# A GRU phase on one core: statistics, normalisation and gathers one round ahead, two operations on other engines, another timetable

## The chip, the core and the metric

The kernel runs on one core of a Trainium2 chip. The metric is the device time in microseconds of one execution of the whole program, lower is better; the verdict compares medians of runs of the kernel before and of the changed one on the same chip.

## The reference

A graph network on 50000 nodes with 128 features and 12500 edges, in four residual blocks with a layer norm ahead of each. The change touches the GRU block and the start of the next, for those nodes that have an edge. With `x` the state, `h = relu(layernorm(x))`, and `neigh1`, `neigh2` the weighted means of h over the edges in either direction:

```
hn  = concat([neigh1 @ W1.T, neigh2 @ W2.T])
gi  = hn @ w_ih.T + b_ih;   gh = h @ w_hh.T + b_hh
r, z = sigmoid(gi + gh)                 (first two thirds)
n   = tanh(gi_n + r * gh_n)
x   = x + n + z * (h - n)
h5  = relu(layernorm(x))
node_hidden = h5 @ W_node + b_node      (then scaled by a batch norm)
message     = gate * filt * node_hidden (gathered per edge)
```

The kernel computes in f32; the products of W1, W2 and w_ih are folded into `wfwd` and `wrev` at the start, sigmoids are written as tanh of half the argument.

## The kernel before, in words

The program is a chain of phases, each a block in which all engines run, with a barrier behind it. `phase_gru` is one of them. It handles the 12800 edge slots as 100 tiles of 128 partitions; each tile has two rows per partition (its source node and its destination node), both resident in SBUF in `c.state`. Four lanes (`FEW`) work at the same time. A lane has its own buffers and two PSUM banks, `left` for the source side and `right` for the destination side, and handles tiles lane, lane + 4, lane + 8 and so on, in 25 rounds.

The order of the work on every engine is written out by `rounds`. `STAGES` is a list of slots; lane l is shifted by l quarters of the list; each engine's program is a walk through the slots, and at each it issues the stages that are its own. A slot sets nothing but the order on an engine. What makes engines meet are semaphores, one set per lane: `count(names, j, name)` is the value that the counter of an engine has when it has finished `name` of round j.

One tile goes through these steps, before the change:

- `load` (GpSimd, three gathers by an index: `into` side 0, `out` sides 0 and 1; SyncE, two direct loads: `into` side 1, `filt`), when the turns of the lane's tile before are done.
- `norm1` on VectorE: batch-norm statistics (L1485) and their aggregation (L1491) of the state; `rstd1` on GpSimd: the power -1/2 (L1495); `h` on VectorE: two `tensor_scalar` (L1510), without relu.
- `turn h` on TensorE (L1542): six transposes, h and `into` to the left bank, `out` to the right; `hT` on ScalarE: three copies out of PSUM (L2071 with relu, L2072, L2074 into `outT`).
- `gates src`, `gates dst` on TensorE: each a bias matmul in bf16 (L2109) and three f32 products of 384 columns (L2110, L2111, L2113), into left and right. Each f32 product is two instructions.
- `rz` on ScalarE (L2079), `n in` on VectorE (L2027, L2031), `n` on ScalarE (L2083).
- `mix` on GpSimd: n + x (L1990); `norm2` on VectorE: h - n with relu of h in the same instruction (L2037), z times it (L2040), the new state (L2044), and the second statistics; `rstd2` on GpSimd; `h5` on VectorE (L1510).
- `turn h5` and `node` on TensorE: two transposes into left, then per side a bias matmul (L2125) and a product (L2126) into right; `h5T` on ScalarE between them (L2087).
- `own` on VectorE: adds a shift and multiplies with `filt` (L2060, L2062); `store` on SyncE (L2005, L2006).

A lane's next tile may be turned when its message is done, since own reads the right bank.

Of the kernel before, what the change touches and what calls it, by code (L numbers as in the profile page):

```python
# [64 lines left out]
def rounds(eng, stages, mine, n, lanes=LANES, unrolled=False, extra=0):  # L65
# [6 lines left out]

    def one(j, now=lanes, before=lanes):
        for slot in range(k):
            for l in range(lanes):
                s = slot - late[l]
                if s >= 0 and l < now and stages[s] in mine:
                    mine[stages[s]](l, j)
                elif s < 0 and l < before and stages[s + k] in mine:
                    mine[stages[s + k]](l, j - 1)  # L80

    one(0, before=0)
    one(1)
    if unrolled:
        for j in range(2, n):
            one(j)
    else:
        with eng.Fori(2, n) as j:
            one(j)
    one(n, now=extra)  # L90
# [1371 lines left out]
class Norm:  # L1462
# [3 lines left out]
    def __init__(self, w, p, u):  # L1466
        self.nc, self.p, self.u = w.nc, p, u
        self.stats = w.sb("stats", [p, u, 9])
        self.mv = w.sb("mv", [p, u, 2])
        self.root = w.sb("root", [p, u])  # L1470
        self.rstd = w.sb("rstd", [p, u])
        self.shift = w.sb("shift", [p, u])
        self.pause = w.one("pause", [p, 1])
# [53 lines left out]
def index_of(rec, t, f):  # L1527

    return rec[:, t, f:f + 1]
# [417 lines left out]
def phase_gru(nc, c, d):  # L1947


    DV = ["stats1", "mean1", "h", "r hn src", "r hn dst", "n in src", "n in dst", "h - n", "z mix", "x", "stats2", "mean2",  # L1950
          "h5", "own", "message"]
    PO = ["rstd1", "n + x1", "rstd2"]
    AC = ["hT", "intoT", "outT", "rz src", "rz dst", "n", "h5T"]
    PE = ["turn h", "turn out", "gates src", "gates dst", "turn h5", "node"]
    STAGES = ["load", "", "norm1", "rstd1", "h", "turn h", "hT", "gates src", "", "gates dst", "", "rz", "n in", "n", "",
              "mix", "norm2", "rstd2", "h5", "turn h5", "h5T", "node", "", "own", "store"]
    with ExitStack() as ctx:
# [7 lines left out]
        norm = Norm(w, P, 2)  # L1965
        left, right = w.banks("left"), w.banks("right")
        loaded, gathered, stored = w.sems("loaded"), w.sems("gathered"), w.sems("stored")
        pe_done, act_done, dve_done, pool_done = w.sems("pe_done"), w.sems("act_done"), w.sems("dve_done"), w.sems("pool_done")
        with nc.Block() as block:
            @block.gpsimd  # L1970
            def _(pool):
                def load(l, j):
                    if again(j):
# [345 lines left out]
```

## Time and profile before

| what | us |
|---|---|
| median of 3 runs | 4675.18 |
| lowest and highest of them | 4672.23 and 8797.91 |
| profiled execution | 4681.21 |
| its span, from the first to the last instruction | 4679.1 |
| GRU phase, in the profile | 3175.3 to 3951 |

The page gives busy shares over the whole span, TensorE 74%, VectorE 65%, GpSimd 59%, ScalarE 47%, and the same in 40 slices. The GRU phase lies in slices 28 to 34 of those, and has other shares than the whole. A time in the rows below is counted from the span's start. In the timeline each row has the start, the duration, the engine, the line, what it writes and reads, the count, and in brackets the idle time ahead of it with what ended it. Instructions overlap at their ends, so the distance between two starts is the pace, and the duration the time until a result is there.

### The profile page before, as it was taken

To read this page: it belongs to the slowest core of one execution; us is meant where nothing else is said; L and a number is where in the kernel's file an instruction comes from. 1 tells how busy PE (TensorE), PEld (TensorE's weight loads), DVE (VectorE), ACT (ScalarE), POOL (GpSimd) and SP (SyncE) were. 2 spreads that over 40 slices of the span, in tenths; PEclk is the share of its full clock that TensorE was granted. 3 is DMA by queue.
4 is the path that set the end of the run, shared out by engine and by line. 5 is a ranking of instruction groups with operands and counts; after the bars stand their busy time and mean duration, and the time that the engine had idled before them with its cause. 6 is when DMAs were issued, how large, how long until landed. Compare 5 with 4: busy or idle time off the path is not lost. (4 is left out here: it accounts for less than half of the span.)

```text
span 4679.1 us, 74940 instructions
## 1 busy us (share of the span) xinstructions
PE 3451.4 (74%) x14875; PEld 2154.3 (46%) x14875; DVE 3026.8 (65%) x13808; ACT 2178.3 (47%) x6059; POOL 2747.0 (59%) x2728
## 2 busy tenths in 40 slices
PE   4887999999999767657564023598999997367752
PEld 2443666666666455546453022344555554333332
DVE  4886888888888578544465752136777776166741
ACT  2555999999999522324233761222333332212210
POOL 2003888888888467244250524656777776777766
PEclk9998999999999756668697565558999998555555
DMA  1000111111111256578796665322323332433332
GB/s 24 0 0 22 45 48 46 46 43 48 46 46 46 37 132 151 143 133 148 164 191 178 136 161 139 91 78 61 70 69 71 67 71 69 119 88 94 93 104 75
DMA packets 575794, 396.84 MB, mean 85 GB/s; under 512 B 137628, under 2 KB 526655, under 8 KB 575622
## 3 DMA queue, kind: packets, MB, share of 16 engines
q1 hardware_dynamic: 461878, 271.93, 20.7%
q0 software_dynamic: 60944, 97.02, 13.1%
q10 hardware_dynamic: 52800, 26.22, 1.9%
q14 instruction: 140, 1.15, 0.1%
q8 instruction: 32, 0.52, 0.0%
HBM read 237.48 MB, written 159.56 MB: 85 GB/s over the span
## 5 line engine op out<-in xcount | busy, mean ns | idle before, releaser
L1495 POOL TENSOR_TENSOR dense_rstd<-dense_mv,power 125x4 f32<-125x4 f32 x400 | 420.6, 1053 | 471.3 <-DVE dense_mv L1491 468.7
L1517 ACT ACTIVATE dense_h<-dense_x,dense_shift,dense_rstd 125x128 f32<-125x128 f32 x1600 | 657.9, 489 | 49.4 <-DVE dense_shift L1504 49.4
L619 POOL DMA_INDIRECT layer_near<-into,rec_by_dst x200 | 202.8, 1014 | 339.0 <-POOLq L62 222.3
L1485 DVE BATCH_NORM_STATS2 dense_stats<-dense_x 125x6 f32<-125x128 f32 x1600 | 348.8, 280 | 13.4 <-DMA dense_x<-x 2.7
L619 POOL DMA_INDIRECT dense_near<-starts,entry x200 | 227.6, 1138 | 47.6 <-issue 44.2
L619 POOL DMA_INDIRECT enter_x<-x,rec_by_dst x200 | 199.9, 999 | 86.8 <-issue 57.3
L390 PE MATMUL dense_bank<-ident,dense_h 125*128 125x125 f32 x1600 | 229.1, 275 | 26.5 <-ACT dense_h L1517 25.0
L619 POOL DMA_INDIRECT filter_near<-from,rec_by_dst x200 | 206.3, 1032 | 64.0 <-issue 60.7
L1495 POOL TENSOR_TENSOR gru_rstd<-gru_mv,power 128x2 f32<-128x2 f32 x200 | 162.5, 813 | 135.2 <-DVE gru_mv L1491 135.2
L619 POOL DMA_INDIRECT gru_out<-from,rec_by_dst x200 | 199.4, 997 | 60.9 <-issue 60.9
L390 PEld LDWEIGHTS dense_bank<-ident,dense_h 125*128 125x128 f32 x1600 | 188.4, 143 | 86.5 <-issue 50.3
L427 PE MATMUL dense_bank<-dense_gT,whhT 128*128 128x500 f32 x400 | 212.4, 613 | 13.8 <-ACT dense_r L491 6.7
L619 POOL DMA_INDIRECT join_near<-into,rec_by_dst x100 | 99.8, 998 | 192.9 <-PEq L1801 106.6
L1761 ACT ACTIVATE layer_hT<-layer_bank 128x256 f32<-128x256 f32 x200 | 76.8, 384 | 286.7 <-PE layer_bank L1542 285.3
L1095 PE MATMUL fwd_bank<-fwd_msg,fwd_equal 128*128 128x128 f32 x200 | 33.2, 334 | 218.8 <-DVE fwd_equal L1082 218.6
L2079 ACT ACTIVATE gru_rz<-gru_right 128x256 f32<-128x256 f32 x100 | 38.4, 384 | 319.9 <-PE gru_right L2113 319.9
L1740 DVE TENSOR_TENSOR layer_s<-layer_near,state 128x256 f32<-128x256 f32 x200 | 85.0, 425 | 151.7 <-DMA layer_near<-into 98.6
L1542 PE MATMUL layer_bank<-ident,layer_s 128*128 128x128 f32 x400 | 95.6, 326 | 113.9 <-DVE layer_s L1740 112.1
L619 POOL DMA_INDIRECT rev_msg<-reverse,rec_by_src x100 | 100.0, 1000 | 134.4 <-POOLq L62 104.2
L817 PE MATMUL order_work<-order_history,order_onloTf 128*128 128x391 f32 x400 | 172.3, 512 | 8.3 <-issue 8.3
L1491 DVE BATCH_NORM_AGGREGATE dense_mv<-dense_stats 125x2 f32<-125x9 f32 x1600 | 158.7, 161 | 17.1
L1548 PE MATMUL enter_bank<-wrT,enter_hT 128*128 128x256 f32 x200 | 113.8, 669 | 44.9 <-ACT enter_hT L1653 44.5
(380 smaller groups left out, 10705.9 us busy)
## 6 DMA issues: line engine op xcount, KB each, us to landing
dense_x<-x SPq DMA_DIRECT2D x100, 224.0 KB
out<-dense_y SPq DMA_DIRECT2D x100, 224.0 KB
sum_msg<-message SPq DMA_DIRECT2D x75, 256.0 KB
into<-sum_sums ACTq DMA_DIRECT2D x75, 256.0 KB, 2.9
kept<-enter_x SPq DMA_DIRECT2D x100, 128.0 KB
layer_near<-into SPq DMA_DIRECT2D x200, 64.0 KB
message<-layer_message SPq DMA_DIRECT2D x200, 64.0 KB, 4.8
layer_x<-kept SPq DMA_DIRECT2D x100, 128.0 KB
```

Source lines behind the costliest of these rows:

```text
L390: last = pe.transpose(bank[l][:, i * ND:(i + 1) * ND], src[l][:, i, :], c.ident[0:ND, 0:ND])
L427: pe.matmul(bank[l][:, 0:GROUP], c.whhT[:, g, :], gT[l][:, :], start=True, stop=True).then_inc(pe_done[l], 1)
L619: return pool.indirect_dma_start(out=out, out_offset=None, in_=table, in_offset=bass.IndirectOffsetOnAxis(ap=index, axis=0), bounds_check= ...
L817: pe.matmul(work[l][:, 0:NHI], onloTf[l][:, :], history[l][:, :], start=True, stop=False)
L1485: last = v.bn_stats(self.stats[l][:, i, 0:6], src[:, i, :])
L1491: last = v.bn_aggr(self.mv[l][:, i, :], self.stats[l][:, i, :])
L1495: return pool.tensor_tensor(self.rstd[l][:, :], self.mv[l][:, :, 1], c.power[0:self.p, 0:self.u], ALU.pow)
L1517: last = self.nc.scalar.activation(out[l][:, i, :], src[:, i, :], ACT.Relu, bias=self.shift[l][:, i:i + 1], scale=self.rstd[l][:, i:i + 1])
L1542: last = pe.transpose(out[:, i * P:(i + 1) * P], src[l][:, i, :], c.ident[:, :])
L1548: pe.matmul(bank[:, 0:2 * D], hT[:, 0:P], both, start=True, stop=True)
L1740: nc.vector.tensor_tensor(s[l][:, :, :], near[l][:, :, :], pair(c.state, at(l, j)), ALU.add).then_inc(dve_done[l], 1)
L1761: nc.scalar.activation(hT[l][:, :], bank[l][:, 0:2 * P], ACT.Relu).then_inc(act_done[l], 1)
```

## The change

`rounds` takes a list `ahead` of stages that run one round early: each is called for all lanes once at the start, and from then on for round j + 1 where other stages are called for j. In `phase_gru` the first statistics, `rstd1`, the first shift, the normalisation into `h`, the three gathers and the load of `into` are ahead. The filter load is its own stage and is not.

- ScalarE normalises: `apply1` and `apply2` each issue a tiny copy on `act_pause` and two activations with relu, scale and bias (`norm.apply`). For that VectorE makes a `shift` per norm (`norm.move`, 128x2), and no longer issues L1510. The relu leaves the copies.
- n + x moves from GpSimd to VectorE, and h - n becomes a plain `tensor_tensor`.
- There are two `Norm` objects with their own buffers, and separate counters for what runs ahead.
- In `node` one bias matmul over both sides takes the place of two.
- The gathers become three stages, each at its own slot, and the timetable has 250 slots in place of 25.

```diff
+def call(stage, l, j):
+    if stage not in ahead: mine[stage](l, j)
+    elif not isinstance(j, int) or j + 1 < n: mine[stage](l, j + 1)
...
+    for stage in ahead:
+        if stage in mine:
+            for l in range(lanes):
+                mine[stage](l, 0)
...
-    STAGES = ["load", "", "norm1", "rstd1", "h", "turn h", "hT", "gates src", "", "gates dst", "", "rz", "n in", "n", "",
-              "mix", "norm2", "rstd2", "h5", "turn h5", "h5T", "node", "", "own", "store"]
+    STAGES = timetable(250, {"load2": 6, "loads": 13, "turn h": 19, "hT": 23, "load1": 44, "gates src": 50, "gates dst": 88,
...
+    AHEAD = ["norm1", "rstd1", "load0", "load1", "load2", "loads", "h", "h act"]
...
-                def mix(l, j):
-                    pool.wait_ge(act_done[l], count(AC, j, "n"))
-                    if again(j):
-                        pool.wait_ge(dve_done[l], count(DV, j - 1, "x"))
-                    pool.tensor_tensor(both[l][:, :, :], n[l][:, :, :], pair(c.state, FEW * j + l), ALU.add).then_inc(pool_done[l], 1)
...
+                def load_filter(l, j):
+                    if again(j):
                         sp.wait_ge(dve_done[l], count(DV, j - 1, "message"))
...
+                    sp.dma_start(filt[l][:, 0, :], tile_rows(d["filter"], at(l, j))).then_inc(filter_loaded[l], 16)
...
-                    norm.apply_here(h, pair(c.state, FEW * j + l), l).then_inc(dve_done[l], 1)
+                def shift1(l, j):
+                    dve.wait_ge(rstd1_made[l], j + 1)
+                    norm1.move(l).then_inc(front_done[l], 1)
...
-                    nc.vector.scalar_tensor_tensor(apart[l][:, :, :], h[l][:, :, :], 0.0, n[l][:, :, :], ALU.max, ALU.subtract)\
-                        .then_inc(dve_done[l], 1)
+                    nc.vector.tensor_tensor(apart[l][:, :, :], h[l][:, :, :], n[l][:, :, :], ALU.subtract).then_inc(dve_done[l], 1)
+                    nc.vector.tensor_tensor(both[l][:, :, :], n[l][:, :, :], pair(c.state, at(l, j)), ALU.add).then_inc(dve_done[l], 1)
...
+                def apply1(l, j):
+                    act.wait_ge(front_done[l], count(FRONT, j, "shift1"))
+                    if again(j):
+                        act.wait_ge(dve_done[l], count(DV, j - 1, "h - n"))
...
+                    nc.scalar.activation(act_pause[:, 1 + 2 * l:2 + 2 * l], act_pause[:, 0:1], ACT.Copy)
+                    norm1.apply(h, pair(c.state, at(l, j)), l).then_inc(h_made[l], 1)
+                def apply2(l, j):
+                    act.wait_ge(dve_done[l], count(DV, j, "shift2"))
+                    nc.scalar.activation(act_pause[:, 2 + 2 * l:3 + 2 * l], act_pause[:, 0:1], ACT.Copy)
+                    norm2.apply(h5, pair(c.state, at(l, j)), l).then_inc(act_done[l], 1)
...
+                    pe.matmul(right[l][:, 0:2 * D], c.ones3[:, :], bc(c.bias3[:, B_NODE_MSG, :], 2), start=True, stop=False)
                     for i in range(2):
-                        o = right[l][:, i * D:(i + 1) * D]
-                        pe.matmul(o, c.ones3[:, :], c.bias3[:, B_NODE_MSG, :], start=True, stop=False)
-                        last = pe.matmul(o, hT[l][:, i * P:(i + 1) * P], c.wnode[:, :], start=False, stop=True)
+                        last = pe.matmul(right[l][:, i * D:(i + 1) * D], hT[l][:, i * P:(i + 1) * P], c.wnode[:, :], start=False, stop=i == 1)
```

What this does to the order is best seen in the engines' programs. TensorE before, one tile's worth of its program in the full rounds of the phase: the first four rows are the turns (h, into and out of one tile, h5 of another), then gates src, node and gates dst.

```order
L1542 MATMUL gru_left<-ident,gru_h 128x128 x2
L1542 MATMUL gru_left<-ident,gru_into 128x128 x2
L1542 MATMUL gru_right<-ident,gru_out 128x128 x2
L1542 MATMUL gru_left<-ident,gru_h 128x128 x2
L2109 MATMUL gru_left<-bias,ones 128x512
...
L2113 MATMUL gru_left<-wrev,gru_outT 128x384
L2125 MATMUL gru_right<-bias,ones 128x128
L2126 MATMUL gru_right<-wnode,gru_hT 128x128
...
L2109 MATMUL gru_right<-bias,ones 128x512
...
L2113 MATMUL gru_right<-wrev,gru_outT 128x384
```

TensorE after, the same stretch (L1557 is the transpose, L2149 to L2153 the gates, L2163 and L2165 the node):

```order
L1557 MATMUL gru_left<-ident,gru_h 128x128 x2
L1557 MATMUL gru_left<-ident,gru_into 128x128 x2
L1557 MATMUL gru_right<-ident,gru_out 128x128 x2
L1557 MATMUL gru_left<-ident,gru_h 128x128 x2
L2149 MATMUL gru_right<-bias,ones 128x512
...
L2153 MATMUL gru_right<-wrev,gru_outT 128x384
L2163 MATMUL gru_right<-bias,ones 128x256
L2165 MATMUL gru_right<-wnode,gru_hT 128x128 x2
L2149 MATMUL gru_left<-bias,ones 128x512
...
L2153 MATMUL gru_left<-wrev,gru_outT 128x384
```

The two gates have changed places: behind the turns stand the destination gates of the tile turned one period ago, and the source gates of the tile just turned come last. In the node one bias row has gone.

GpSimd at the start of the phase, before (L619 is a gather, L1495 the power):

```order
L1970 UNCONDITIONAL_BRANCH
L619 DMA gru_into<-into,rec_by_dst 128x128
L619 DMA gru_out<-from,rec_by_dst 128x128 x2
L1495 TENSOR_TENSOR gru_rstd<-gru_mv,power 128x2
```

and after (L634 is the gather, L1510 the power), with the first full round behind it:

```order
L1993 UNCONDITIONAL_BRANCH
L1510 TENSOR_TENSOR gru_first_rstd<-gru_first_mv,power 128x2 x4
L634 DMA gru_into<-into,rec_by_dst 128x128 x4
L634 DMA gru_out<-from,rec_by_dst 128x128 x12
L634 DMA gru_into<-into,rec_by_dst 128x128
L634 DMA gru_out<-from,rec_by_dst 128x128
L1510 TENSOR_TENSOR gru_first_rstd<-gru_first_mv,power 128x2
L1510 TENSOR_TENSOR gru_second_rstd<-gru_second_mv,power 128x2
```

Before, three gathers stand ahead of the first turn. After, four powers and nine gathers do: the third gather of tile 0 is the fifth of the twelve in one row.

VectorE, one tile's worth, after (L2083 and L2085 are own and message, L1519 the shifts):

```order
L2061 TENSOR_TENSOR gru_apart<-gru_h,gru_n 128x256
L2062 TENSOR_TENSOR gru_both<-gru_n,state 128x256
...
L1519 SCALAR_TENSOR_TENSOR gru_first_shift<-gru_first_mv,gru_first_rstd 128x2
L2083 TENSOR_TENSOR gru_own<-gru_right,bias 128x256
L2085 TENSOR_TENSOR gru_message<-gru_right,gru_filt 128x128
L1519 SCALAR_TENSOR_TENSOR gru_second_shift<-gru_second_mv,gru_second_rstd 128x2
```

Own and message now stand between the second moments and the second shift, which is where L1510 stood twice, on either side of them.

## Rows read from the trace of the kernel before

**Rows 1.** Stretches (us; busy us and count of each engine, clock, DMA share, GB/s).
```profile
3198.00:3933.00 735.00, 677.77 (x2716) 388.89 (x2715) 554.02 (x2329) 232.00 (x679) 521.70 (x582) 1.00 0.31 69
```

**Rows 2.** Timeline, TensorE's own rows over one period and the next turn.
```profile
3501.32 0.38 PE L1542 MATMUL gru_left<-ident,gru_h 128*128 128x128 f32 x2
...
3501.98 0.38 PE L1542 MATMUL gru_left<-ident,gru_h 128*128 128x128 f32 x2
...
3502.95 0.38 PE L2109 MATMUL gru_left<-bias,ones 3*128 3x512 bf16 x1 [0.59 <-ACT gru_outT L2074]
...
3504.66 0.81 PE L2113 MATMUL gru_left<-wrev,gru_outT 128*128 128x384 f32 x2
...
3505.40 0.22 PE L2125 MATMUL gru_right<-bias,ones 3*128 3x128 bf16 x1
...
3505.55 0.49 PE L2126 MATMUL gru_right<-wnode,gru_hT 128*128 128x128 f32 x2
...
3505.97 0.23 PE L2125 MATMUL gru_right<-bias,ones 3*128 3x128 bf16 x1
...
3506.55 0.38 PE L2109 MATMUL gru_right<-bias,ones 3*128 3x512 bf16 x1
...
3508.26 0.81 PE L2113 MATMUL gru_right<-wrev,gru_outT 128*128 128x384 f32 x2
...
3508.90 0.38 PE L1542 MATMUL gru_left<-ident,gru_h 128*128 128x128 f32 x2
```

**Rows 3.** Timeline of the join phase, ScalarE's normalisation and a tiny activation.
```profile
2650.92 0.88 ACT L1517 ACTIVATE join_h<-state,join_shift,join_rstd 128x128 f32 x2 [0.30 <-DVE join_shift L1504]
2651.70 0.19 ACT L1498 ACTIVATE join_root<-join_mv 128x2 f32<-128x2 f32 x1
```

**Rows 4.** Groups of instructions, 3200 to 3940 (busy us, mean ns | idle before, releaser).
```profile
L1495 POOL TENSOR_TENSOR gru_rstd<-gru_mv,power 128x2 f32<-128x2 f32 x195 | 158.8, 814 | 132.3 <-DVE gru_mv L1491 132.3
...
L2037 DVE SCALAR_TENSOR_TENSOR gru_apart<-gru_h,gru_n 128x256 f32<-128x256 f32 x98 | 96.8, 987 | 0.5 <-ACT gru_n L2083 0.5
...
L1990 POOL TENSOR_TENSOR gru_both<-gru_n,state 128x256 f32<-128x256 f32 x98 | 72.0, 734 | 8.5 <-ACT gru_n L2083 4.3
...
L2040 DVE SCALAR_TENSOR_TENSOR gru_u<-gru_rz,gru_apart 128x256 f32<-128x256 f32 x98 | 42.4, 433 | 3.4
...
L2109 PE MATMUL gru_left<-bias,ones 3*128 3x512 bf16 x98 | 37.6, 384 | 57.8 <-ACT gru_outT L2074 57.8
```

**Rows 5.** Timeline, VectorE behind the node, and what it does next.
```profile
3506.82 0.42 DVE L2060 TENSOR_TENSOR gru_own<-gru_right,bias 128x256 f32<-128x256 f32 x1
...
3507.17 0.28 DVE L2062 TENSOR_TENSOR gru_message<-gru_right,gru_filt 128x128 f32<-128x128 f32 x1
...
3507.36 0.59 DVE L1510 TENSOR_SCALAR gru_h<-state,gru_mv,gru_rstd 128x128 f32 x2
```

**Rows 6.** Landing: the keys of the next phase (timeline), and the page's DMA issues.
```profile
3954.69 2.26 SPq L1246 DMA_DIRECT2D nodes_keys<-key_rows  x5
...
3957.66 2.45 DVE L1283 TENSOR_SCALAR nodes_equal<-nodes_keys,key_by_src 128x128 f32<-128x128 uint16 x12 [6.79 <-DMA nodes_keys<-key_rows]
...
message<-layer_message SPq DMA_DIRECT2D x200, 64.0 KB, 4.8
```

**Rows 7.** Timeline, start of the phase.
```profile
3178.59 1.00 POOL L619 DMA_INDIRECT gru_out<-from,rec_by_dst  x1 [0.30 <-issue]
...
3181.93 0.66 PE L1542 MATMUL gru_left<-ident,gru_h 128*128 128x128 f32 x2 [10.15 <-DMA gru_out<-from,rec_by_dst]
...
3184.04 0.60 PE L2109 MATMUL gru_left<-bias,ones 3*128 3x512 bf16 x1 [0.60 <-ACT gru_outT L2074]
...
3188.72 0.60 PE L2109 MATMUL gru_right<-bias,ones 3*128 3x512 bf16 x1
```

**Rows 8.** Timeline, the last tile's turn and the phase's last message.
```profile
3933.38 0.38 PE L1542 MATMUL gru_left<-ident,gru_h 128*128 128x128 f32 x2
...
3950.60 0.28 DVE L2062 TENSOR_TENSOR gru_message<-gru_right,gru_filt 128x128 f32<-128x128 f32 x1
```

More of the change, by code:

```diff
@@ L76, in one @@
                 s = slot - late[l]
[L77 to L80, printed above, removed]
+                if s >= 0 and l < now:
+                    call(stages[s], l, j)
+                elif s < 0 and l < before:
+                    call(stages[s + k], l, j - 1)
+    for stage in ahead:
+        if stage in mine:
+            for l in range(lanes):
+                mine[stage](l, 0)
     one(0, before=0)
     one(1)
+    full = n - 1 if ahead else n
     if unrolled:
-        for j in range(2, n):
+        for j in range(2, full):
             one(j)
     else:
-        with eng.Fori(2, n) as j:
+        with eng.Fori(2, full) as j:
             one(j)
+    if ahead:
+        one(n - 1)
     one(n, now=extra)
@@ new lines, in rstd1, with rstd2 @@
+                def rstd1(l, j):
+                    pool.wait_ge(front_done[l], count(FRONT, j, "mean1"))
+                    if again(j):
+                        pool.wait_ge(h_made[l], j)
+                    norm1.power(pool, c, l).then_inc(rstd1_made[l], 1)
+                def rstd2(l, j):
+                    pool.wait_ge(dve_done[l], count(DV, j, "mean2"))
+                    norm2.power(pool, c, l).then_inc(rstd2_made[l], 1)
+                rounds(pool, STAGES, {"load0": load(into, 0, "into", R_SRC_IN), "load1": load(out, 0, "from", R_SRC_OUT),
+                                      "load2": load(out, 1, "from", R_DST_OUT), "rstd1": rstd1, "rstd2": rstd2}, n_rounds, FEW,
+                       unrolled=True, ahead=AHEAD)
@@ L2009, in _ @@
+                    sp.dma_start(tile_rows(d["reverse"], at(l, j)), message[l][:, 0, :]).then_inc(stored[l], 16)
+                rounds(sp, STAGES, {"loads": load, "filt": load_filter, "store": store}, n_rounds, FEW, ahead=AHEAD)
                 for l in range(FEW):
-                    sp.wait_ge(stored[l], 32 * TILES // FEW)
+                    sp.wait_ge(stored[l], 32 * n_rounds)
             @block.vector
             def _(dve):
-                def norm1(l, j):
-                    norm.moments(dve, l, pair(c.state, FEW * j + l), dve_done, lambda s: count(DV, j, s + "1"))
@@ L2017, in apply1, with moments1 @@
[L2017 to L2021 removed]
+                def moments1(l, j):
+                    norm1.moments(dve, l, pair(c.state, at(l, j)), front_done, lambda s: count(FRONT, j, s + "1"))
+                def shift1(l, j):
+                    dve.wait_ge(rstd1_made[l], j + 1)
+                    norm1.move(l).then_inc(front_done[l], 1)
```

113 lines of the change are left out of this document (59 added, 54 removed).

## The prediction, as it was put on record before the changed kernel ran

> **What bounds the phase now.** I read the stretch table first. From 3198 to 3933 us TensorE is busy 677.77 of 735 us at a granted clock of 1.00 (2.4 GHz), VectorE 554.02, GpSimd 521.70, ScalarE 232.00 [rows 1]. So the GRU phase belongs to TensorE, and the question is what keeps TensorE from its last tenth. The timeline of one period shows it: the turn of a tile starts at 3501.32 and the next tile's at 3508.90, so a tile takes 7.58 us, 97 of them in the stretch [rows 1, 2]. Inside, matmul follows matmul except in one place: the turns of h5 start at 3501.98, and the gates' bias matmul starts only at 3502.95, with 0.59 us of it put down to a wait for ScalarE's copy into outT [rows 2]. TensorE turns a tile and wants its gates next; only the h5 turn (0.22) covers ScalarE's three copies. The other engines' waits are harmless as long as TensorE has none.
>
> **The order.** In the new timetable a period on TensorE is: turn tile t+1, turn h5 of t-2, gates dst of t, node of t-2, gates src of t+1. The slots only fix each engine's order; times follow from waits. From a tile's turn to its first gates there are now a turn, an h5 turn, gates dst and a node, some 4.2 us of work; today they are 1.63 apart with the wait in them (3501.32 to 3502.95). So the 0.59 wait goes. What stays at that place is the hand-over from transposes to a bf16 bias matmul: 0.22 for the pair of turns plus 0.10, the amount by which an f32 gate pair takes longer when a bias matmul follows (3504.66 to 3505.40 is 0.74, where it is 0.64 if a turn follows, 3508.26 to 3508.90) [rows 2]. So 0.97 becomes 0.32: -0.65 per tile. The ends: 0.59 if the hand-over from turns keeps all of today's drain, 0.75 if it is free.
>
> **The node.** Before: bias 0.15 (3505.40 to 3505.55), product 0.42 (to 3505.97), and both again, done at 3506.55: 1.15 [rows 2]. After: one bias matmul over the 256 columns, then two products. The second bias matmul goes (0.15 to 0.16), its columns come back (128 at 2.4 GHz, 0.05), and one change between f32 and bf16 goes (0.10). That is -0.20 at best and -0.10 if the products keep 0.42; I take -0.15. The Trainium skill (TensorE: Matmul & The Clock Gate, LDWEIGHTS) has a weight load take its columns over 1.2 GHz, 107 ns for 128, whatever the rows: by that alone the saving would be 0.107 per tile, 4 us less over the phase; no row here shows the load apart.
>
> A TensorE period is then 7.58 - 0.65 - 0.15 = 6.78 us, if nothing else ends last.
>
> **Do the others fit in 6.78?** Per tile, over 97 tiles:
> ScalarE 2.39 now. Added: two normalisations. The same instruction takes 0.78 from the start of a pair to the next operation (2650.92 to 2651.70), 0.88 with its tail, and a tiny activation 0.19 [rows 3]; so 2 x 0.97 = 1.94, in all 4.33.
> VectorE 5.71 now. Two pairs of applications of 0.59 go (-1.18 [rows 5]), two shifts come (0.16 each, an estimate: half an application, which has 128 columns where a shift has 2; +0.32), n + x costs what a two-input operation of its size costs, 0.433 (L2040). h - n is 987 ns on average, over twice z's operation of the same size, and GpSimd's n + x of 734 ns on average runs beside it [rows 4]; with that gone, it should fall to 0.43 (-0.55). Sum 4.73.
> GpSimd 5.38 now, 0.73 goes, 4.65, and with 0.30 of issue before an out gather [rows 7] and less before into about 5.4.
> All fit. The Trainium skill (SBUF — State Buffer, Who interferes with whom) says that a VectorE instruction with two SBUF inputs contends with a GpSimd instruction that reads SBUF, and that the later one fully blocks. For h - n beside n + x the trace agrees. For the power operation, which reads SBUF too, rows decide: L2040 has two SBUF inputs and a mean of 433 ns although 195 powers of 814 ns run in the stretch [rows 4]. By the rule alone up to 0.8 per power could come back on VectorE, 6.3 of 6.78: it is in the rival on the chain.
>
> **In-order waits.** Tightest on the way back to TensorE: node of t-2 ends, own waits for it, the second shift of t-1 is queued behind own on VectorE, ScalarE's normalisation into h5 waits for that shift, and TensorE's turn h5 of t-1 for the normalisation. Own starts 0.27 after the node's stream ends (3506.55 to 3506.82), and 0.54 later VectorE is free again (message 3507.17, its 0.28 overlapping the next) [rows 2, 5]; shift 0.16, pause 0.19, pair 0.88, some 0.1 for semaphores: 2.1 us. TensorE in that time does gates src (2.35) and a turn (0.66): 3.0. Slack 0.9, so the chain costs nothing, and costs one for one beyond. Behind own wait n in and the new norm of the next tile, but VectorE is idle 2.0 of 6.78. On GpSimd, load2 waits for a turn on TensorE with both powers queued behind it; its cycle of 5.4 leaves 1.4 before shift2 is late.
> On SyncE the filter load leaves the start of its tile's round: it now stands behind the load of `into` that waits for the turn of tile t+3, and own of t waits for it. Turn done 0.6, two issues of 0.45 (five in 2.26 [rows 6]), landing L, own 0.54, shift, pause and pair 1.2, less the 0.66 of the turn: the period must be at least L + 2.6, or L + 2.9 with register work before each issue. No landing of these 64 KB is to be seen in this phase. From below: the keys of the next phase are issued from 3954.69 and VectorE starts on them at 3957.66, so at most 3.0; from above: 4.8, the page's median for a 64 KB store [rows 6]. I take 3.0, the nearer row in kind (a load, light traffic): 5.6 to 5.9 is under 6.78, hidden.
>
> **The start.** Before, GpSimd gathers tile 0 first, the third gather starts at 3178.59, and the first turn waits for it until 3181.93 [rows 7], 2.3 after the gather's end. After, GpSimd does four powers first (its first instruction today is at 3176.0, two pitches of 1.30 earlier; the moments it then waits for are worth some 0.7, an estimate; four times 0.814: 3180.0), then all four load0, four load1, and load2 of tile 0 is the ninth gather: 3180.0 + 8 x 1.30 = 3190.4, + 1.0 + 2.3 = 3193.7. First turn +11.8 us. From the first turn to the fifth: before 31.3 (counted back from the last, 3933.38 less 95 x 7.58 = 3213.3); after 2.1 for the copies, 4.7 at the lower clock (3184.04 to 3188.72 [rows 7]), then gates and turns back to back: 0.66, 3.0 (the clock recovers in it), 2.35, 0.66, 2.45, 2.35, 0.66, 0.3, 2.45, 1.0, 2.35, together 25.0. -6.3.
>
> **The middle.** 95 periods from turn 4 to turn 99: 95 x (-0.80) = -76.0.
>
> **The end.** Before, the last turn starts at 3933.38 and the last message at 3950.60 (ends 3950.88): 17.5 [rows 8]. After, the turn 0.66, h5 turn 0.3, gates dst of 98, node of 96, gates src of 99, an h5 turn and gates dst of 99: 9.5 to the last gates, then own of 97 and shift of 98 (1.9), n in 0.9, n 0.5, mixing and moments 2.5, power 0.8, shift and pair 1.3, turn, copy, node and own at the lower clock 3.8: 11.7. Sum 21.2: +3.7.
>
> **Sum.** 11.8 - 6.3 - 76.0 + 3.7 = -66.8. The profiled execution took 4681.21 (span 4679.1), so it becomes 4614.4; it stands 6 us above the median of 4675.18, which becomes 4608. Nothing outside the phase changes. Bounds: a period of 6.89 (0.59 and 0.10) gives 4619; 6.63 (0.75 and 0.20) gives 4594.
>
> **The rivals.**
> 1. Chain late. If the way node - own - shift - h5 - turn takes more than the 0.9 of slack longer (the contention rule's 0.8 on VectorE, register work ahead of ScalarE's dynamic operands), TensorE waits at turn h5. Each 0.1 beyond costs 9.5 us: with 0.3, 4637; with 0.6, 4665. For it: ScalarE has most added and stands in-order behind a shift. Against it: 0.9 is a lot beside operations of 0.16 to 0.9.
> 2. Filter load late, and the phase slower. If a load lands 4.8 us after issue, the period is 7.4 to 7.7; at 5.5, 8.1 to 8.4. From a period of about 7.48 on, the ramp's and the end's +9.2 outweighs the gain: 4675 + 9 + 95 x (P - 7.58), so 4733 at P = 8.1. It decides from L = 4.6 to 4.9. For it: the page's 4.8. Against it: 3.0 in the only load seen from a standstill, DMA at 0.31 of its share [rows 1].
> 3. It doesn't do what it says: the wait reappears before another matmul (gates dst waits on the same outT count, which should be long past) and only the +9.2 remains: 4684. No row speaks for it; the orders of the five engines fit together.
> 4. More than 2% gained: needs a period under 6.5, i.e. gate matmuls faster than their 2.35; at clock 1.00 no row offers that.
>
> **Chances.** Forecast 0.75 (4594 to 4622), chain late 0.14 (4622 to 4672), filter load late 0.06, of which slower 0.04, wait that reappears 0.03, over 2% gained 0.02. The range must leave at most 2 in 10 out: 4594 to 4645 holds the forecast's own and more than half of the chain's. 2% is 93.5 us, about what a measurement of this kernel can tell from no change: under 4581.7 or over 4768.7. Faster by that 0.02, slower 0.02 (a filter load beyond 5.7 us), within 0.96.
>
> **What would show it.** Right: the L2109 row's counterpart waiting for outT has under 5 us in place of 57.8 [rows 4]; turns 6.7 to 6.9 apart; h - n near 0.43 us; first turn some 18 us after the phase's first instruction; ScalarE near 4.3 us per tile. Wrong: TensorE waiting for ScalarE's h5 (rival 1); VectorE's own or message waiting for a DMA of filt (rival 2); h - n or the mixing at 0.8 beside the powers; GpSimd's shift late behind gathers.

## The result and the profile after

The changed kernel takes 4592.6 us (median of 4 runs, 4590.88 to 4594.32) where the kernel before takes 4673.45: a ratio of 0.9827, 95% interval 0.9807 to 0.9846. The 4673.45 is the median of three runs, since the fourth, of 8797.91, was in a slow state and is left out of the ratio. That is 80.9 us less, 1.7%, whose interval lies clear of no change and which stays inside the 2% of the forecast "within 2%". It is 15 us faster than forecast, and 1.4 us below the lower end of the range. The profiled execution took 4593.95 us, its span is 4592.2.

In the profile the GRU phase lasts from 3170.46 to 3862.44, 692.0 us, where it was 775.6 (3175.30 to 3950.88): -83.6. The phases ahead of it took 4.8 less in this profile, those behind it 1.5 more; the change touches neither.

The stretch table over the full rounds; the columns are those of [rows 1].
```profile
3215.00:3850.00 635.00, 635.00 (x2587) 368.66 (x2586) 435.04 (x2188) 388.10 (x1242) 416.15 (x466) 1.00 0.35 78
```
The profile shows no idle time on TensorE any more: 635.00 of 635, at the clock it had before (1.00). That is not the same as no time to gain: the pauses of 0.10 us that are the subject below are counted as busy. The other engines have shares of 0.61 to 0.69. The timeline of one period, TensorE's rows and those of the chain that leads back to it (some of TensorE's product rows are left out):
```profile
3501.15 0.28 PE L2163 MATMUL gru_right<-bias,ones 3*128 3x256 bf16 x1
...
3501.36 0.71 PE L2165 MATMUL gru_right<-wnode,gru_hT 128*128 128x128 f32 x4
...
3502.00 0.39 PE L2149 MATMUL gru_left<-bias,ones 3*128 3x512 bf16 x1
3502.29 0.42 DVE L2083 TENSOR_TENSOR gru_own<-gru_right,bias 128x256 f32<-128x256 f32 x1 [1.53 <-PE gru_right L2165]
...
3502.83 0.16 DVE L1519 SCALAR_TENSOR_TENSOR gru_second_shift<-gru_second_mv,gru_second_rstd 128x2 f32<-128x2 f32 x1
...
3503.02 0.20 ACT L2105 ACTIVATE gru_act_pause<-gru_act_pause 128x1 f32<-128x1 f32 x1 [0.53 <-DVE gru_second_shift L1519]
...
3503.15 0.88 ACT L1532 ACTIVATE gru_h<-state,gru_second_shift,gru_second_rstd 128x128 f32 x2
...
3504.36 0.38 PE L1557 MATMUL gru_left<-ident,gru_h 128*128 128x128 f32 x2
...
3505.01 0.38 PE L1557 MATMUL gru_left<-ident,gru_h 128*128 128x128 f32 x2
...
3505.33 0.39 PE L2149 MATMUL gru_right<-bias,ones 3*128 3x512 bf16 x1
...
3507.78 0.28 PE L2163 MATMUL gru_right<-bias,ones 3*128 3x256 bf16 x1
...
3510.98 0.38 PE L1557 MATMUL gru_left<-ident,gru_h 128*128 128x128 f32 x2
```
Four readings, each against [rows 2]. The turn of a tile starts at 3504.36 and the next at 3510.98: a period of 6.62 us, where it was 7.58. Behind the turns of h5 (3505.01) the gates' bias matmul comes after 0.32 (3505.33) without a wait; that was 0.97 with 0.59 of wait. The node takes 0.85 (3501.15 to 3502.00), where it took 1.15. And the chain from the node back to TensorE ends with h5 at 3504.03 (3503.15 plus 0.88), 0.98 ahead of the turn that reads it (3505.01).

-0.65 and -0.30 are -0.95, and 7.58 less that is 6.63: with these two steps the whole period is explained to 0.01.

The groups of the changed operations over the same stretch (idle time before each, and what ended it, behind the bar):
```profile
L1510 POOL TENSOR_TENSOR gru_first_rstd<-gru_first_mv,power 128x2 f32<-128x2 f32 x94 | 68.6, 730 | 5.1 <-DVE gru_first_mv L1506 3.1
...
L2083 DVE TENSOR_TENSOR gru_own<-gru_right,bias 128x256 f32<-128x256 f32 x96 | 40.8, 425 | 138.0 <-PE gru_right L2165 138.0
L2062 DVE TENSOR_TENSOR gru_both<-gru_n,state 128x256 f32<-128x256 f32 x96 | 40.2, 419 | 0.0
L2064 DVE SCALAR_TENSOR_TENSOR gru_u<-gru_rz,gru_apart 128x256 f32<-128x256 f32 x96 | 40.2, 419 | 0.0
...
L2149 PE MATMUL gru_left<-bias,ones 3*128 3x512 bf16 x96 | 36.9, 385 | 0.0
...
L2061 DVE TENSOR_TENSOR gru_apart<-gru_h,gru_n 128x256 f32<-128x256 f32 x96 | 36.7, 382 | 1.4 <-ACT gru_n L2122 1.4
```
h - n takes 382 ns on average, where it took 987 [rows 4], and the bias matmul of the source gates has no idle time before it, where it had 57.8 us. VectorE waits for the node (138.0 us before own) and never for a DMA: the filter load is in time.

**Where the time of the phase went**, in the four parts of the prediction's sum:

| part | forecast | measured | from |
|---|---|---|---|
| phase start to first turn | +11.8 | +11.5 | 18.16 after (3188.62), 6.63 before |
| first turn to fifth | -6.3 | -7.1 | 24.24 after (to 3212.86), 31.35 before (to 3213.28) |
| 95 periods | -76.0 | -90.7 | 629.4 after (to 3842.23), 720.1 before (to 3933.38) |
| last full turn to phase end | +3.7 | +2.7 | 20.2 after, 17.5 before |
| sum | -66.8 | -83.6 | |

Three parts lie within 1.0 us of the forecast. The miss is in the middle, 14.7 of 16.8. The start of the changed kernel, from the timeline:
```profile
3170.46 36.73 SPq L2022 DMA_DIRECT2D gru_into<-into  x8
...
3171.87 2.73 POOL L1510 TENSOR_TENSOR gru_first_rstd<-gru_first_mv,power 128x2 f32<-128x2 f32 x4 [15.04 <-DVE gru_first_mv L1506]
...
3185.27 1.00 POOL L634 DMA_INDIRECT gru_out<-from,rec_by_dst  x1 [0.30 <-issue]
...
3188.62 0.66 PE L1557 MATMUL gru_left<-ident,gru_h 128*128 128x128 f32 x2 [21.68 <-DMA gru_out<-from,rec_by_dst]
```
GpSimd does four powers and then twelve gathers one after the other; the third gather of the first tile is the ninth of them, from 3185.27, and the first turn waits for it, 2.35 after its end.

### The profile page after: what moved, and what is told of

The parts are those of the page before. It is cut to its first block and busy times, and to the rows that moved or that the text cites. A ratio compares the mean times of both kernels' runs of the same rounds, so it can differ in the third digit from the quotient of the medians.

```text
span 4592.2 us, 75436 instructions
## 1 busy us (share of the span) xinstructions
PE 3408.2 (74%) x14775; PEld 2130.4 (46%) x14775; DVE 2915.0 (63%) x13717; ACT 2345.0 (51%) x6659; POOL 2658.3 (58%) x2628
## 5 line engine op out<-in xcount | busy, mean ns | idle before, releaser
L1510 POOL TENSOR_TENSOR dense_rstd<-dense_mv,power 125x4 f32<-125x4 f32 x400 | 420.4, 1053 | 470.4 <-DVE dense_mv L1506 467.7
L634 POOL DMA_INDIRECT layer_near<-into,rec_by_dst x200 | 203.3, 1017 | 341.7 <-POOLq L62 227.4
L634 POOL DMA_INDIRECT gru_out<-from,rec_by_dst x200 | 207.0, 1035 | 177.3 <-PE gru_right L1557 153.7
L634 POOL DMA_INDIRECT dense_near<-starts,entry x200 | 227.9, 1139 | 47.7 <-issue 44.3
L634 POOL DMA_INDIRECT enter_x<-x,rec_by_dst x200 | 200.0, 1000 | 86.8 <-issue 57.0
L634 POOL DMA_INDIRECT filter_near<-from,rec_by_dst x200 | 208.2, 1041 | 64.0 <-issue 60.7
L634 POOL DMA_INDIRECT join_near<-into,rec_by_dst x100 | 99.4, 994 | 189.8 <-PEq L1816 105.1
L1557 PE MATMUL layer_bank<-ident,layer_s 128*128 128x128 f32 x400 | 95.4, 326 | 114.7 <-DVE layer_s L1755 113.4
L634 POOL DMA_INDIRECT rev_msg<-reverse,rec_by_src x100 | 100.1, 1001 | 130.6 <-POOLq L62 100.4
L791 ACT ACTIVATE order_onloT<-order_work 128x128 bf16<-128x128 bf16 x200 | 55.4, 277 | 175.5 <-PE order_work L817 175.4
L1563 PE MATMUL layer_bank<-wrT,layer_hT 128*128 128x256 f32 x400 | 143.7, 446 | 0.6
```

What stands on the lines that cost most here:

```text
L634: return pool.indirect_dma_start(out=out, out_offset=None, in_=table, in_offset=bass.IndirectOffsetOnAxis(ap=index, axis=0), bounds_check= ...
L1510: return pool.tensor_tensor(self.rstd[l][:, :], self.mv[l][:, :, 1], c.power[0:self.p, 0:self.u], ALU.pow)
L1557: last = pe.transpose(out[:, i * P:(i + 1) * P], src[l][:, i, :], c.ident[:, :])
L1563: pe.matmul(bank[:, 0:2 * D], hT[:, 0:P], both, start=True, stop=True)
```

## The experiments

Four questions were open: whether the merged node bias is really worth 0.30 per tile and why; what the engine moves are worth; whether the order of the gates and the work ahead are one gain or two; and how much the chain over ScalarE has left. Each ratio is against the kernel before, timed on the same chip; its median was 4695.98 on the first chip (four kernels), 4680.76 on the second (four) and 4695.28 on the third (three). Where an expectation below gives a time in us, it was worked out from 4674 and from 4593 for the changed kernel, and the first chip is slower by 0.5%; so such a time is compared as a ratio: 4645 means 0.9937, and so on.

**One node bias, in the kernel before.**
```diff
 # before_one_node_bias
-for i in range(2):
-    pe.matmul(o, c.ones3, c.bias3[:, B_NODE_MSG, :], start=True, stop=False)
+pe.matmul(right[l][:, 0:2 * D], c.ones3, bc(c.bias3[:, B_NODE_MSG, :], 2), start=True, stop=False)
```


> The kernel before, with one bias matmul over 256 columns in the node in place of two over 128; nothing else. Theory A (each visit of TensorE to a bf16 bias matmul between f32 products costs three times 0.10 us: the way in, the way out, and the second instruction behind it, beside its columns): the node goes from 1.15 to 0.85 us, the time from 4674 to 4645. Rival B (the term as it stood in the prediction, 0.15 per tile): 4660. Rival C (the 0.30 belongs to the new order, where the node follows the destination gates): 4665 to 4674 here.

Measured: 4669.07 us, ratio 0.9937 (0.9919 to 0.9955), -26.9 us. TensorE's timeline in it:
```profile
3504.14 0.28 PE L2123 MATMUL gru_right<-bias,ones 3*128 3x256 bf16 x1
...
3504.34 0.71 PE L2125 MATMUL gru_right<-wnode,gru_hT 128*128 128x128 f32 x4
...
3504.99 0.39 PE L2109 MATMUL gru_right<-bias,ones 3*128 3x512 bf16 x1
```
The node takes 0.85 (3504.14 to 3504.99), the period 7.28, with the wait for outT still 0.59 in each. So 0.30 per tile belongs to this edit alone, also in the old order. By ratio the rivals are out: 4660 would be 0.997 and 4665 or more 0.998, both above the interval.

**Two node biases, in the changed kernel.** The same edit turned round.
```diff
 # after_two_node_biases
-pe.matmul(right[l][:, 0:2 * D], c.ones3, bc(c.bias3[:, B_NODE_MSG, :], 2), start=True, stop=False)
+for i in range(2):
+    pe.matmul(o, c.ones3, c.bias3[:, B_NODE_MSG, :], start=True, stop=False)
```


> The changed kernel with the node's two bias matmuls back. Theory A: period 6.92 in place of 6.62, 4622 us. Rival B: 6.77, 4607 us. If VectorE's or ScalarE's chain set the period instead of TensorE, nothing moves: 4593.

Measured: 4643.71 us, ratio 0.9892 (0.9871 to 0.9913), period 6.93 (turns 3500.72 and 3507.65 in its timeline), node 1.15. Against 0.9827 the edit gives back 0.0065, some 30 us, 0.32 per period. The rival's 4607 would be 0.9857, below the interval. What is left, 52 us under the kernel before, is the order's with the start and the end.

**The node bias beside the gates' bias.** Call it a visit when TensorE goes from f32 products to bf16 and back. If the cost hangs on this visit from f32 products to a bf16 bias matmul, and not on the matmul's columns, then a bias matmul put beside another one should save it again.
```diff
 # after_bias_beside
 def turn5(l, j):
     ...
     turn_pair(pe, c, left[l], h5, l).then_inc(pe_done[l], 1)
+    pe.matmul(right[l][:, 0:2 * D], c.ones3, bc(c.bias3[:, B_NODE_MSG, :], 2), start=True, stop=False)
 def node(l, j):
-    pe.matmul(right[l][:, 0:2 * D], c.ones3, bc(c.bias3[:, B_NODE_MSG, :], 2), start=True, stop=False)
```


> The changed kernel with the node's bias matmul moved up behind the h5 turns, where the bias matmul of the destination gates follows it, so that both are one visit. Theory A: the period falls by 0.30 to 6.32 us, 4563 us. Rival: a bias matmul costs its weight load (0.09 to 0.11 us) wherever it stands, so nothing falls but at most 0.1: 4583 to 4593.

Measured: 4580.91 us, ratio 0.9757 (0.974 to 0.9774), period 6.33. TensorE's timeline in it:
```profile
3501.34 0.28 PE L2160 MATMUL gru_right<-bias,ones 3*128 3x256 bf16 x1
3501.46 0.37 PE L2149 MATMUL gru_right<-bias,ones 3*128 3x512 bf16 x1
...
3503.80 0.61 PE L2165 MATMUL gru_right<-wnode,gru_hT 128*128 128x128 f32 x4
3504.34 0.39 PE L2149 MATMUL gru_left<-bias,ones 3*128 3x512 bf16 x1
```
Its weight loads in the same stretch (PEld is the part of TensorE that loads a matmul's fixed operand, beside the matmuls that run):
```profile
3501.35 0.09 PEld L2149 LDWEIGHTS gru_right<-bias,ones 3*128 3x128 bf16 x1
...
3503.48 0.74 PEld L2165 LDWEIGHTS gru_right<-wnode,gru_hT 128*128 128x128 f32 x4
```
The same matmul with the same 256 columns takes 0.12 here (3501.34 to 3501.46), where it took 0.21 to the first product; the four instructions of the products take 0.54 (3503.80 to 3504.34), where they took 0.64. The third 0.10 is the way in that the gates ahead of the node no longer pay: their last product takes 0.64 (3503.16 to 3503.80), where it took 0.74 (3500.41 to 3501.15). No work went, neither a matmul nor a weight load (27 of each per period in both kernels: 1629 and 1628 in 400 us at 6.62, 1707 and 1706 at 6.33), and the period is 0.29 shorter.

**One visit per period.** All three bias matmuls in one place, ahead of the source gates.
```diff
 # after_one_visit
 def gates(i, bank):
     def go(l, j):
         ...
-        pe.matmul(o[:, :], c.ones3, bias_rows, start=True, stop=False)
+        if i == 0: bias(left[l]); bias(right[l])
 ...
+def node_bias(l, j):                      # slot 174: just ahead of gates src
+    pe.wait_ge(dve_done[l], count(DV, j, "n in dst"))
+    pe.matmul(right[l][:, 0:2 * D], c.ones3, bc(c.bias3[:, B_NODE_MSG, :], 2), start=True, stop=False)
```


> The changed kernel with all three bf16 bias matmuls of a period in one place, ahead of the source gates: the node's of the tile one period on, and both gates' of the tile just turned. Theory A (a visit costs 0.30 us beside its columns): two visits fewer, period 6.02 us, 60 us less than the changed kernel, ratio to before about 0.970. Rival: the other engines bind first (GpSimd 5.2 to 5.4 us per tile with waits in between, the way node - own - shift - h5 - turn), so that TensorE waits again and the period stays above 6.2: ratio 0.975 or more.

Measured: 4542.89 us, ratio 0.9702 (0.9685 to 0.9719), period 6.03. Its timeline:
```profile
3501.06 0.38 PE L1557 MATMUL gru_left<-ident,gru_h 128*128 128x128 f32 x2
...
3504.41 0.28 PE L2174 MATMUL gru_right<-bias,ones 3*128 3x256 bf16 x1
3504.53 0.37 PE L2145 MATMUL gru_left<-bias,ones 3*128 3x512 bf16 x1
3504.75 0.37 PE L2145 MATMUL gru_right<-bias,ones 3*128 3x512 bf16 x1
3505.05 0.91 PE L2155 MATMUL gru_left<-whhT,gru_hT 128*128 128x384 f32 x2
...
3507.09 0.38 PE L1557 MATMUL gru_left<-ident,gru_h 128*128 128x128 f32 x2
```
Four kernels now stand in a row: the same products, and four, three, two and one visits of TensorE to bf16 in a period of 6.93, 6.62, 6.33 and 6.03 us. A visit costs 0.30. At this period the filter load begins to be waited for. From the chain of waits of this kernel between 3300 and 3700, and from its timeline:
```profile
DVE gru_own L2083 <- DMA gru_filt<-filter: 6.6, 13, 0.8
```
```profile
3538.63 0.74 SPq L2027 DMA_DIRECT2D gru_filt<-filter  x1
...
3540.84 0.42 DVE L2083 TENSOR_TENSOR gru_own<-gru_right,bias 128x256 f32<-128x256 f32 x1 [0.44 <-DMA gru_filt<-filter]
```
In these 400 us 13 of some 66 tiles wait, 6.6 us in all, which TensorE doesn't notice (busy 400.00 of 400). From issue to use it is 2.2 us: the first landing of these 64 KB that can be read.

**Normalisations back on VectorE.** n + x stays on VectorE; the order and the rounds ahead stay too.
```diff
 # after_normalise_on_vector
 def shift1(l, j):
     ...
-    norm1.move(l).then_inc(front_done[l], 1)
+    norm1.apply_here(h, pair(c.state, at(l, j)), l).then_inc(front_done[l], 1)
 def shift2(l, j):
     ...
-    norm2.move(l).then_inc(dve_done[l], 1)
+    norm2.apply_here(h5, pair(c.state, at(l, j)), l).then_inc(dve_done[l], 1)
-def apply1(l, j): ...
-def apply2(l, j): ...
```


> The changed kernel's order, round ahead and separate buffers, but the normalisations on VectorE again (two tensor_scalar each, relu in the copies and in h - n), n + x still on VectorE. Theory: TensorE sets the period, VectorE goes from about 4.7 to 5.6 us of 6.62 and the way from own to the h5 turn gets shorter: 4590 to 4598 us. Rival: ScalarE's part is needed for the gain, VectorE's queue makes TensorE wait: 4605 us or more, with waits of TensorE for VectorE's h5.

Measured: 4609.33 us, ratio 0.982 (0.9802 to 0.9839), not to be told from 0.9827. Its stretch table:
```profile
3300.00:3700.00 400.00, 400.00 (x1631) 232.28 (x1629) 326.00 (x1509) 138.06 (x423) 284.08 (x304) 1.00 0.34 79
```
VectorE has 326.00 of 400 where ScalarE has 138.06, and TensorE is never idle. So the move of the normalisation to ScalarE is worth nothing by itself at this period. The 4609.33 us would fall to the rival (4605 or more) if it were read as it stands; on this chip the rival starts at a ratio of 0.985, above the interval.

**The old order of the gates, with everything else of the change.**
```diff
 # after_old_gate_order
-"load1": 44, "gates src": 50, "gates dst": 88,
+"gates src": 26, "load1": 44, "gates dst": 50,
```


> The changed kernel with everything ahead as it is, but TensorE's gates in the order of the kernel before: the source gates of a tile right behind its turn and the h5 turn, the node, the destination gates. Theory (the swap is worth the 0.65 that the hand-over went down by): TensorE waits 0.59 us per tile for outT again, period 7.27, 65 us more than the changed kernel, ratio 0.996 to 0.997. Rival: with statistics and normalisation out of the way ScalarE copies earlier, and most of the wait stays away: ratio under 0.990.

Measured: 4678.94 us, ratio 0.9965 (0.9954 to 0.9975), period 7.28. Its timeline:
```profile
3505.08 0.38 PE L1557 MATMUL gru_left<-ident,gru_h 128*128 128x128 f32 x2
...
3506.05 0.39 PE L2149 MATMUL gru_left<-bias,ones 3*128 3x512 bf16 x1 [0.59 <-ACT gru_outT L2113]
```
The wait is back to the hundredth, with the 0.97 of [rows 2]. The period is that of the kernel before with one node bias (7.28); of the 28.5 us that 95 x 0.30 gives, 16.3 arrive. In its profile the first turn comes 18.2 after the phase's start (6.6 before) and the phase ends 19.7 after the last full turn (17.5 before), 13.8 us together, which take the rest. Work ahead and the engine moves buy nothing without the swap.

**Nothing ahead, with the new order of the gates.** All stages of a tile in one round; the gathers and the first norm stand ahead of the turn.
```diff
 # after_not_ahead
-AHEAD = ["norm1", "rstd1", "load0", "load1", "load2", "loads", "h", "h act"]
+AHEAD = []
-{"load2": 6, "loads": 13, "turn h": 19, ..., "load0": 111, ..., "h act": 243, ...}
+{"load0": 0, "load1": 1, "load2": 2, "loads": 3, "norm1": 4, "rstd1": 6, "h": 8, "h act": 12, "turn h": 19, ...}
```


> The changed kernel with nothing ahead: gathers, loads, statistics, power, shift and normalisation of a tile stand just ahead of its turn in the timetable, the rest of the timetable as it is. Theory: GpSimd issues a tile's gathers only behind the power of the period before, 4.2 us ahead of the next turn, and they take 3.9 plus 2.3 to land; TensorE waits some 2 us or more per tile for gathers, ratio over 1.0. Rival: the order alone carries the gain, ratio 0.983 to 0.985.

Measured: 4943.77 us, ratio 1.0556 (1.0535 to 1.0577). The row in its timeline, and the line of its waits over 3300 to 3700:
```profile
3506.86 0.49 PE L1557 MATMUL gru_left<-ident,gru_h 128*128 128x128 f32 x2 [3.31 <-DMA gru_into<-into]
```
```profile
PE gru_left L1557 <- DMA gru_into<-into: 62.2, 33, 3.3
```
TensorE waits for the loads at 33 turns, 1.9 us each, and 17.8 us more for ScalarE's h. The period is about 10.1 us (turns at 3496.74 and 3506.86), 3.5 more than in the changed kernel. The waits are 2.0 of it. The rest, some 1.5, is TensorE's own work, which takes 8.1 us per tile: the granted clock is 0.86 in these 400 us, in which TensorE is busy for 319.60, where it was 1.00 in the changed kernel. The new timetable needs the round ahead, since the source gates now stand late in a lane's round and what is left of it doesn't cover gathers and norm. This run holds one particular list of slots; that no other list without work ahead would do better is not shown.

**A longer chain over ScalarE.** The pair of normalisations into h5 is made two times and three times; the extra pairs go into buffers that nobody reads, so the kernel does only more work.
```diff
 # after_h5_2, after_h5_3
+for spare in spares:                      # one spare, two spares
+    norm2.apply(spare, pair(c.state, at(l, j)), l)
 norm2.apply(h5, pair(c.state, at(l, j)), l).then_inc(act_done[l], 1)
```


> The changed kernel with the normalisation into h5 made twice in a row (once into a spare buffer), 0.78 to 0.80 us more on the way own - shift - h5 - turn h5. Theory (slack 0.98 by the trace of the changed kernel): no wait, ratio 0.982 to 0.983. Rival (slack under 0.8 once queues shift): ratio 0.985 or more, TensorE waiting for ScalarE's h5.

> The changed kernel with the normalisation into h5 made three times in a row (twice into spare buffers), 1.56 us more on the way own - shift - h5 - turn h5 and on ScalarE's queue. Theory (slack 0.9 to 1.0 us on that way, then one for one): period 7.2, some 55 us more than the changed kernel, ratio 0.994, TensorE waiting for ScalarE's h5. Rival: the slack is larger because all waits slide (VectorE's 1.4 ahead of own): ratio under 0.986.

Measured: with 0.8 more on the chain 4617.57 us, ratio 0.9836 (0.9821 to 0.9851), period 6.63, TensorE busy 400.00 of 400; with 1.6 more 4651.56 us, ratio 0.9931 (0.9912 to 0.995), period 7.28, and TensorE waits:
```profile
3507.54 0.44 PE L1557 MATMUL gru_left<-ident,gru_h 128*128 128x128 f32 x2 [0.44 <-ACT gru_h L1532]
```
0.8 is free and 1.6 costs 0.65 per period, so the slack lies near 0.95, which is what the timeline of the changed kernel shows (0.98) and near the 0.9 forecast. The 0.95 takes it that beyond the slack the chain costs one for one. The first rival's mechanism exists; it was 0.98 away.

**The start lane by lane.** The first round ahead gathers lane 0 first, then does the powers, then the other lanes' gathers, lane after lane.
```diff
 # after_lane_by_lane
-for stage in ahead:
-    for l in range(lanes): mine[stage](l, 0)
+for l in range(lanes):
+    the loads of lane l
+    if l == 0: the other stages ahead, for all lanes
```


> The changed kernel, but at the start the three gathers of lane 0 come first, then statistics and powers of all lanes, then the gathers lane by lane. Theory (the first turn waits for the ninth gather and four powers): first turn 7 us behind the phase's start in place of 18, 11 us less, ratio about 0.980. Rival: tile 1 and 2 then wait for their gathers, and nothing or only some 3 us is left: 0.982.

Measured: 4589.82 us, ratio 0.9802 (0.9781 to 0.9823). The first turn starts at 3182.43, 5.9 after the phase's first gather (3176.49), as in the kernel before, so the 11.5 of the start are an effect of the order in which the gathers are issued. What that is worth the ratios don't settle, since their intervals overlap, but the profiles do: the phase takes 686.5 us (3175.80 to 3862.3) where the changed kernel has 692.0. So 5.5 us of the 11.5 arrive, and the turns behind the first lose the rest. That lies between the theory (11) and the rival (3 or nothing).

**One visit and lane by lane together.** Its edit is the two diffs `after_one_visit` and `after_lane_by_lane`.

> The changed kernel with one visit for all bias matmuls of a period and the gathers lane by lane at the start. Theory: the gains add, 60 us and 10 to 12 us less than the changed kernel, ratio 0.967 to 0.968. Rival: at a period of 6.03 the later lanes' gathers are late at the start, ratio 0.970 as without them.

Measured: 4547.3 us, ratio 0.9684 (0.9671 to 0.9697). This is the version with the lowest ratio, 3.2% under the kernel before and about 1.5% under the changed one (0.9684 over 0.9827). Next to one visit alone (0.9702) the intervals overlap again; in the profiles the phase takes 628.9 us, and 633.0 with one visit alone. Own waits there for the filter load 14 times in 400 us, 10.2 us in all.

## Why the prediction came out as it did

- **What bounds the phase.** TensorE, as argued: it was busy for nine tenths and now is for all of it. That the other engines' load doesn't matter is shown by the run with VectorE at 326 of 400.
- **The order: -0.65.** Forecast and measured to the hundredth, 0.97 to 0.32, and shown to be the swap's by the run with the old order of the gates. Its two edges, 0.59 and 0.75, were not needed.
- **The node: the step that failed.** The mechanism was right as far as it went (a second bias matmul goes, and a change between f32 and bf16 with it), the size was not: I took -0.15, with -0.10 and -0.20 as ends, and it is -0.30. 0.15 x 95 is 14.3 us, of the 14.7 by which the middle was short. The step added up what goes: the second bias matmul's 0.15, one way in of 0.10, less 0.05 for columns that come back. It left one thing out, which the rows of the changed kernel show when TensorE's rows are asked for in narrow stretches; each row is the same group of instructions, in a stretch that ends later:
```profile
3501.36 0.38 PE L2165 MATMUL gru_right<-wnode,gru_hT 128*128 128x128 f32 x1
...
3501.36 0.49 PE L2165 MATMUL gru_right<-wnode,gru_hT 128*128 128x128 f32 x2
...
3501.36 0.60 PE L2165 MATMUL gru_right<-wnode,gru_hT 128*128 128x128 f32 x3
...
3501.36 0.71 PE L2165 MATMUL gru_right<-wnode,gru_hT 128*128 128x128 f32 x4
```
  A product in f32 is two instructions. The group's end moves by 0.11 with each: that is their pace, and four of them would be done in 0.43. They take 0.64 to the next bias matmul (3501.36 to 3502.00). Half of the 0.21 more is the way into bf16, which the sum held; the other half was missing in it: by the same narrow view the second f32 instruction behind a bias matmul starts 0.21 after the first (3501.36, 3501.57), and the third and fourth follow at 0.11 (3501.68, 3501.80). The bias matmul itself takes 0.21 to the first product, 0.11 of it for its 256 columns at 2.4 GHz, so 0.10 is a way out. That makes three times 0.10 beside the columns, where the sum held two. [Rows 2] have it already: three pairs of transposes of this size take 0.66 (3501.32 to 3501.98), 0.22 a pair, and the node's pair takes 0.42 between its bias matmuls. Without a bias matmul on its two sides a pair falls by 0.20, not by 0.10, and 0.20 + 0.15 - 0.05 is the 0.30 that was measured.

  The weight loads of the changed kernel show something about these three places:
```profile
3501.15 0.09 PEld L2163 LDWEIGHTS gru_right<-bias,ones 3*128 3x128 bf16 x1 [0.55 <-issue]
...
3501.36 0.52 PEld L2165 LDWEIGHTS gru_right<-wnode,gru_hT 128*128 128x128 f32 x4
```
  Elsewhere a load starts one matmul ahead of its own: with the bias beside, the node's first load starts at 3503.48 for a product that starts at 3503.80. Next to a change of type it has no such lead: the bias matmul's load starts with the bias matmul (3501.15), and the first product's load with the product (3501.36). The second load starts at 3501.47, 0.10 ahead of its matmul. The kernel before has the same: loads at 3505.39 and 3505.55 for matmuls at 3505.40 and 3505.55. A load takes 0.09 in bf16 here, and the pauses are of that size. So the pauses go with loads that have lost their lead; that the lost lead is their cause is not shown by a run.
- **The range.** It failed for the same reason. 4594 was worked out from -0.75 and -0.20, and the second was called "at best". It was the best of one way of counting; the other way, from the pace of f32 instructions without any bf16 in between, would have given -0.30, and the range would have started near 4585.
- **The Trainium skill's rule on the weight load** (TensorE: Matmul & The Clock Gate, LDWEIGHTS), by which the prediction made the saving 0.107 per tile, was set against this. The runs decide: 0.30. That is more than one load, and with the bias beside another the 0.29 are saved though the number of loads per period stays 27. A bias matmul behind another one takes its columns and no more (3504.53 to 3504.75 for 512, 0.22, in the run with one visit), with its load beside. So no load is saved; loads that lie open are still a candidate for the cause, as said above.
- **The other engines.** ScalarE takes 4.05 per tile (388.10 over 95.9 tiles; forecast 4.33), VectorE 4.54 (4.73), GpSimd 4.34 (4.65). All were a little under, ScalarE because the two normalisations with their pauses add 1.66 (4.05 less 2.39) and not 1.94, GpSimd because its powers take 691 to 730 ns and no longer 814. The shift takes 158 to 160 ns, the estimate was 0.16.
- **h - n**: forecast 0.43, measured 0.382 on average. Its excess in the kernel before was the operation beside it, not its form with relu: with normalisations back on VectorE it has the old form again, n + x stays off GpSimd, and it takes 0.383. In the kernel before, this is the timeline of GpSimd and VectorE in one period:
```profile
3511.06 0.72 POOL L1990 TENSOR_TENSOR gru_both<-gru_n,state 128x256 f32<-128x256 f32 x1
3511.26 0.80 DVE L2037 SCALAR_TENSOR_TENSOR gru_apart<-gru_h,gru_n 128x256 f32<-128x256 f32 x1
...
3511.74 0.90 POOL L1495 TENSOR_TENSOR gru_rstd<-gru_mv,power 128x2 f32<-128x2 f32 x1
3512.09 0.42 DVE L2040 SCALAR_TENSOR_TENSOR gru_u<-gru_rz,gru_apart 128x256 f32<-128x256 f32 x1
```
  h - n starts while GpSimd adds n + x and takes 0.80; z's operation starts while GpSimd raises to the power and takes 0.42, its undisturbed time; the power takes 0.90 there, and 0.69 to 0.73 on average in the changed kernel. So GpSimd's 128x256 addition holds VectorE up, and its power over 128x2 doesn't, as the prediction took it. The changed kernel is no further test of the second half: in its period above the powers run beside statistics and a shift, not beside a 128x256 operation.
- **The rivals.** Chain late: slack 0.98 in the profile and between 0.8 and 1.6 by the two runs; it would begin where forecast. Filter load late: it lands 2.2 us after its issue in the run with one visit, so the bound from which TensorE would wait is a period of 2.2 + 2.6, 4.8, an estimate from one landing; above it a late filter load only eats slack, as it does there at 6.03. The 4.8 us of a store was no guide to it. The wait doesn't reappear elsewhere (TensorE is busy 635.00 of 635). A gain over 2% needs a period under 6.5: the prediction looked for it in faster gates and found none; it lay in the bias matmuls, and three of the runs have it (0.9757, 0.9702, 0.9684).
- **Start and end.** +11.5 and -7.1 against +11.8 and -6.3; +2.7 against +3.7. Each is close, and their errors together made the forecast 2.1 us too slow.

## What to carry to other kernels

Where one engine is busy for nine tenths, price its steps by the distance between starts, and price a removed step twice: once by what it occupies, and once by what its neighbours take where it isn't there. If the two differ, the range has to hold both. Running a stage's inputs a round ahead earned nothing by itself here; it earned by freeing the order on the bounding engine, here the 0.65 of a swap. And a busy share of 1.00 doesn't say that nothing is left: here it was worth putting the bf16 bias matmuls next to each other, since four visits to bf16 in a period cost 0.9 us more than one.

## What the runs showed of the hardware that was not expected

A visit to a bf16 matmul of 3 rows between f32 products costs 0.30 us beyond its columns at the 2.4 GHz level, in three parts of 0.10: before it, behind it, and between the first and second f32 instruction after it. It shows in four comparisons of two kernels as 0.29 to 0.31 of period for one visit that goes. At these places weight loads start without their usual lead, but what in TensorE makes the pauses is not shown; whether they hang on the change of type or on the small number of rows wasn't tried, since every bias matmul here has both. And 64 KB loaded in this phase are there 2.2 us after the issue, with the DMA engines busy for a share of 0.37.
